# Row-tiled score products for three heads, with stages reordered, in a two-layer transformer kernel

**Profiler page.** How to read it: one execution, slowest core, us unless ns; L and a number is a source line. 1 busy time by engine, 2 the same in 40 slices (tenths; PEclk the granted TensorE clock), 3 DMA queues, 4 the chain that set the end, 5 groups by cost and what they waited for, 6 DMA issues and landing times.

```text
span 540.3 us, 12238 instructions
## 1 busy us (share of the span) xinstructions
PE 459.5 (85%) x3969; PEld 331.6 (61%) x3969; DVE 393.6 (73%) x1013; ACT 292.9 (54%) x634; POOL 176.1 (33%) x253
## 2 busy tenths in 40 slices
PE   0367787989999899988998999999999999988646
PEld 0246655865588557865687568855785578745234
DVE  1877827987688968895798778886789589843560
ACT  1421275347942885367735794388536863677053
POOL 0624403640364106520453036411651054203000
PEclk9998998999999999999999999999999999999768
DMA  8051003200420023001310032003200130000100
GB/s 257 24 183 41 2 20 110 71 3 4 130 69 4 11 60 121 18 10 48 104 47 12 21 109 69 12 1 110 87 2 11 53 116 27 12 4 16 55 3 11
DMA packets 30773, 27.94 MB, mean 52 GB/s; under 512 B 5272, under 2 KB 28024, under 8 KB 29720
## 3 DMA queue, kind: packets, MB, share of 16 engines
q1 hardware_dynamic: 29032, 24.36, 14.7%
q10 hardware_dynamic: 1712, 3.21, 1.8%
HBM read 21.04 MB, written 6.66 MB: 51 GB/s over the span
## 4 chain that ended last, share of the span: by engine, by line
PE 41%; DVE 27%; ACT 11%; issue 10%; DMA 5%; SPq 3%; POOL 2%; DVEq 0%; ACTq 0%; POOLq 0%
DVE nm L1117 11%; ACT ex L847 7%; PE pvb L597 6%; PE ring L567 5%; PE acc L691 5%; PE ring L578 4%; PE side L678 4%; PE side L680 4%; PE side L679 3%; PE side L698 3%; DVE hu L1130 2%; DMA wv<-in_wv_dram 2%; PE side L557 1%; DVE fam L966 1%; DVE fv L973 1%
## 5 line engine op out<-in xcount | busy, mean ns | idle before, releaser
L1117 DVE TENSOR_REDUCE nm<-ring 128x2 f32<-128x512 f32 x256 | 163.5, 684 | 20.8 <-PE ring L567 19.8
L847 ACT ACTIVATE ex<-ring 128x512 f32<-128x512 f32 x256 | 135.9, 611 | 30.4 <-PE ring L578 29.7
L922 POOL TENSOR_TENSOR hT<-hu,pb 128x256 f32<-128x256 f32 x128 | 94.1, 747 | 76.1 <-DVE hu L1130 53.3
L862 ACT ACTIVATE sg<-side 128x256 f32<-128x256 f32 x128 | 48.9, 382 | 101.5 <-PE side L680 101.5
L567 PE MATMUL ring<-kst,qst 128*128 128x256 f16 x512 | 90.7, 284 | 9.1 <-DMA kst<-k_d 6.0
L578 PE MATMUL ring<-qst,kst 128*128 128x256 f16 x512 | 86.5, 279 | 13.2 <-DMA qst<-m_d 4.7
L678 PE MATMUL side<-xT,wgu 128*128 128x256 f16 x256 | 70.9, 277 | 7.6 <-DVE hu L1130 6.5
L691 PE MATMUL acc<-wdn,hT 128*128 128x128 f32 x512 | 71.8, 278 | 1.9 <-POOL hT L922 1.9
L578 PEld LDWEIGHTS ring<-qst,kst 128*128 128x128 f16 x512 | 42.8, 100 | 46.2 <-ACT ex L847 15.6
L597 PE MATMUL pvb<-ex,vaug 128*32 128x256 f32 x1024 | 69.7, 385 | 1.5 <-ACT ex L847 1.4
L679 PE MATMUL side<-xT,wgu 128*128 128x256 f16 x256 | 70.5, 275 | 0.0
(11 more groups left out here) (147 smaller groups left out, 607.1 us busy)
## 6 DMA issues: line engine op xcount, KB each, us to landing
pb<-p_d SPq DMA_DIRECT2D x8, 1024.0 KB, 4.7
qst<-q_d SPq DMA_DIRECT2D x64, 52.0 KB
q_d<-qk SPq DMA_DIRECT2D x16, 192.0 KB, 2.6
kst<-k_d SPq DMA_DIRECT2D x64, 48.0 KB
wgu<-in_wgu_dram ACTq DMA_DIRECT2D x1, 2048.0 KB, 9.2
k_d<-qk SPq DMA_DIRECT2D x8, 192.0 KB, 2.4
xin<-in_x_dram SPq DMA_DIRECT2D x8, 128.0 KB, 2.1
out_dram<-xout SPq DMA_DIRECT2D x8, 128.0 KB, 1.9
```

The lines of the kernel that those rows point to most:

```text
L847: act.activation(ex[:, g, n % GRP, :, :], ring[h][:], ACT.Exp, scale=SCALE[l]).then_inc(ring_read[h], 1)
L862: act.activation(sg[:, n % HB, :], bank[:, 0:TOK], ACT.Silu, scale=1.0 / W_UP).then_inc(sg_set, 1)
L922: pool.tensor_tensor(hT[:, n % HB, :], hu[:, n % HB, :], pb[:, n // FC, :], ALU.mult).then_inc(hT_set, 1)
L1117: dve.tensor_reduce(nm[l][:, n % GRP, n // GRP, :], ring[h][:], AX_X, ALU.max, negate=True).then_inc(ring_read[h], 1)
```

**Timings so far.**

- median of 3 runs: 541.13 us (539.65 to 541.73)
- the profiled execution: its time, its span: 542.14 us, 540.3 us
- busy share of the span: PE, PEld, DVE, ACT, POOL: 85%, 61%, 73%, 54%, 33%
- `s` products (L567): 512 matmuls, idle before them 9.1 us
- `st` products (L578): 512 matmuls, idle before them 13.2 us
- maxima (L1117): 256 reductions, 163.5 us busy
- exponentials (L847): 256 activations, 135.9 us busy
- granted TensorE clock, mean: 0.975

**Computes.**

```python
xn = _layernorm(x, axis=-1)
x = x + _L0_attn_ref(xn, ...) + _L0_ffn_ref(xn, ...)
xn = _layernorm(x, axis=-1)
x = x + _L1_attn_ref(xn, ...) + _L1_ffn_ref(xn, ...)
return x

# the attention of both layers, per row and head (n = 256 tokens, d = 8)
attn = jnp.einsum('bghnd,bhsd->bghns', q, k) * scaling
attn = jax.nn.softmax(attn, axis=-1)
out = jnp.einsum('bghns,bhsd->bghnd', attn, v)
```

**Modification.** Two things. `heads_beside` cuts each unbroken run of `s` and `st` steps in TensorE's list into sets of heads on different row groups. A set whose first step is in `TILED` and that has three or four heads is computed with their matmuls interleaved, each over its own 32-row group alone; TensorE waits for all the banks of the set before the first. Every other head is computed over 128 rows as before. In a turn in the middle of the loop, `("st", 0, 8)` and `("s", 1, 14)` are each followed by a head of their own row group, so they stay single; `("st", 1, 9)` forms a set with heads 10 and 11. That set occurs in seven of the turns, and `("st", 0, 8)` with 9 and 10 in the first turn alone. The entries of `ELSEWHERE_ON` for `dve` and `pool` move steps on engines where those steps stand for no work or pass only such steps; the three for `act` go.

The list `ORDER` is moved by a few places: layer norm of layer 0 (`ln`) and the first `hqt` go to the head of the turn, the second `hqt` goes to where `v` stood ahead of `ot`, `v` of layer 0 goes behind `wo`, heads 9 to 11 of `st` go behind `xt` of layer 1, and `pv` 1 of layer 1 goes behind the `q` projections.

```diff
--- before.py
+++ after.py
@@ -77,38 +77,52 @@
 
 
 ORDER = [
-    ("s", 1, 0), ("st", 0, 0), ("s", 1, 1), ("s", 1, 2), ("st", 0, 1), ("ln", 0, 0), ("st", 0, 2), ("s", 1, 3),
-    ("st", 0, 3), ("s", 1, 4), ("st", 0, 4), ("s", 1, 5), ("st", 0, 5), ("st", 0, 6), ("la", 0, 0), ("s", 1, 6),
-    ("hqt", 1, 0), ("s", 1, 7), ("s", 1, 8), ("xt", 0, 0), ("s", 1, 9), ("pv", 0, 0), ("st", 0, 7),
-    ("s", 1, 10), ("st", 0, 8), ("s", 1, 11), ("st", 0, 9), ("s", 1, 12), ("s", 1, 13), ("hqt", 1, 1),
-    ("st", 0, 10), ("s", 1, 14), ("s", 1, 15), ("pv", 0, 1), ("st", 0, 11), ("m", 1, 0), ("st", 0, 12),
-    ("rt", 0, 0), ("st", 0, 13), ("st", 0, 14), ("st", 0, 15), ("qk", 0, 0), ("pv", 0, 2), ("pv", 0, 3),
-    ("wt", 0, 0), ("ev", 0, 0), ("v", 0, 0), ("ot", 0, 0), ("st", 1, 0), ("at", 0, 0), ("st", 1, 1),
-    ("st", 1, 2), ("st", 1, 3), ("wo", 0, 0), ("ln", 1, 0), ("st", 1, 4), ("la", 1, 0), ("st", 1, 5),
-    ("st", 1, 6), ("st", 1, 7), ("st", 1, 8), ("pv", 1, 0), ("st", 1, 9), ("st", 1, 10), ("st", 1, 11),
-    ("pt", 0, 0), ("xt", 1, 0), ("st", 1, 12), ("pv", 1, 1), ("xq", 1, 0), ("st", 1, 13), ("xq", 1, 1),
-    ("xq", 1, 2), ("q", 1, 0), ("q", 1, 1), ("xq", 1, 3), ("s", 0, 0), ("s", 0, 1), ("xqt", 1, 0), ("s", 0, 2),
...
-    ("down", 0, 10), ("moe", 0, 12), ("moe", 0, 13), ("hid", 0, 12), ("down", 0, 11), ("moe", 0, 14),
-    ("moe", 0, 15), ("hid", 0, 13), ("down", 0, 12), ("hid", 0, 14), ("down", 0, 13), ("hid", 0, 15),
-    ("hq", 1, 3), ("at", 1, 0), ("fin", 1, 0), ("down", 0, 14), ("keep", 1, 0), ("down", 0, 15),
+    ("st", 0, 0), ("hqt", 1, 0), ("ln", 0, 0), ("s", 1, 0), ("s", 1, 1), ("s", 1, 2), ("st", 0, 1),
+    ("la", 0, 0), ("st", 0, 2), ("s", 1, 3), ("st", 0, 3), ("s", 1, 4), ("xt", 0, 0), ("st", 0, 4), ("s", 1, 5),
+    ("st", 0, 5), ("s", 1, 6), ("s", 1, 7), ("s", 1, 8), ("s", 1, 9), ("st", 0, 6), ("pv", 0, 0), ("s", 1, 10),
+    ("st", 0, 7), ("s", 1, 11), ("st", 0, 8), ("s", 1, 12), ("st", 0, 9), ("s", 1, 13), ("s", 1, 14),
+    ("st", 0, 10), ("s", 1, 15), ("pv", 0, 1), ("st", 0, 11), ("m", 1, 0), ("st", 0, 12), ("rt", 0, 0),
+    ("st", 0, 13), ("st", 0, 14), ("st", 0, 15), ("qk", 0, 0), ("pv", 0, 2), ("pv", 0, 3), ("ev", 0, 0),
+    ("wt", 0, 0), ("hqt", 1, 1), ("ot", 0, 0), ("st", 1, 0), ("at", 0, 0), ("st", 1, 1), ("st", 1, 2),
+    ("wo", 0, 0), ("v", 0, 0), ("st", 1, 3), ("st", 1, 4), ("st", 1, 5), ("st", 1, 6), ("ln", 1, 0),
+    ("st", 1, 7), ("st", 1, 8), ("la", 1, 0), ("pv", 1, 0), ("pt", 0, 0), ("xt", 1, 0), ("st", 1, 9),
+    ("st", 1, 10), ("st", 1, 11), ("xq", 1, 0), ("st", 1, 12), ("xq", 1, 1), ("q", 1, 0), ("xq", 1, 2),
+    ("q", 1, 1), ("xq", 1, 3), ("s", 0, 0), ("pv", 1, 1), ("st", 1, 13), ("xqt", 1, 0), ("s", 0, 1),
+    ("s", 0, 2), ("st", 1, 14), ("st", 1, 15), ("fg", 1, 0), ("s", 0, 3), ("pv", 1, 2), ("pv", 1, 3),
...
+    ("st", 0, 8),
+    ("s", 1, 14),
+    ("st", 1, 9),
 ]
 
 
 ELSEWHERE_ON = {
-    "act": {
-        ("s", 0, 7): ("fh", 1, 1),
-        ("moe", 0, 13): ("hid", 0, 12),
-        ("st", 1, 11): ("xt", 1, 0),
+    "dve": {
+        ("q", 1, 1): ("s", 0, 3),
     },
+    "pool": {
+        ("fh", 1, 1): ("moe", 0, 0),
+        ("st", 0, 8): ("s", 1, 12),
+        ("s", 1, 9): ("s", 1, 8),
+        ("hid", 0, 4): ("down", 0, 1),
+        ("st", 1, 2): ("v", 0, 0),
+        ("s", 1, 2): ("la", 0, 0),
+        ("down", 0, 6): ("v", 1, 0),
+    },
+}
+
+
+TILED = {
+    ("st", 0, 8),
+    ("s", 1, 14),
+    ("st", 1, 9),
 }
 
 
@@ -180,6 +194,26 @@
                     self.at[kind, step] = n
                     n += takes[step[0]]
             self.count[kind] = [len(range(h, n, BANKS[kind])) for h in range(BANKS[kind])]
+
+
+def heads_beside(steps, k):
+
+
+    first = k
+    while first > 0 and steps[first - 1][0] in ("s", "st"):
+        first -= 1
+    while True:
+        beside = []
+        while (first + len(beside) < len(steps) and steps[first + len(beside)][0] in ("s", "st")
+               and steps[first + len(beside)][2] % GRP not in [head[2] % GRP for head in beside]):
+            beside.append(steps[first + len(beside)])
+        if len(beside) < 3 or beside[0] not in TILED:
+            beside = beside[:1]
+        if first == k:
+            return beside
+        first += len(beside)
+        if first > k:
+            return []
 
 
 class Section:
@@ -557,27 +591,31 @@
                     last = pe.transpose(bank[:, q * P:(q + 1) * P], src[:, q, :], ident[:])
                 last.then_inc(full, 1)
 
-            def scores(sec, l, n, b):
-                h, v = sec.unit("ring", ("s", l, n))
-                if n == 0:
-
-                    pe.wait_ge(qk_stacked[l], 128 * b + 128)
+            def head_free(sec, step):
+
+                name, l, n = step
+                h, v = sec.unit("ring", step)
+                if n == 0 and name == "s":
+
+                    pe.wait_ge(qk_stacked[l], 128 * [sec.row + 1, sec.row - 1][l] + 128)
+                elif n == 0:
+
+                    pe.wait_ge(m_stacked[l], 32 * (sec.row - l) + 32)
                 pe.wait_ge(ring_read[h], v - 1)
-                for q in range(QT):
-                    last = pe.matmul(ring[h][:, q, :], qst[l][:, n // GRP, q * P:(q + 1) * P], kst[l][:, n, :],
-                                     start=True, stop=True)
-                last.then_inc(ring_full[h], 1)
-
-            def turned_scores(sec, l, n, b):
-                h, v = sec.unit("ring", ("st", l, n))
-                if n == 0:
-
-                    pe.wait_ge(m_stacked[l], 32 * b + 32)
-                pe.wait_ge(ring_read[h], v - 1)
-                for kt in range(QT):
-                    last = pe.matmul(ring[h][:, kt, :], kst[l][:, n, kt * P:(kt + 1) * P], qst[l][:, n // GRP, :],
-                                     start=True, stop=True)
-                last.then_inc(ring_full[h], 1)
+
+            def head_tile(sec, step, t, tiled):
+
+                name, l, n = step
+                h, _ = sec.unit("ring", step)
+                at = 32 * (n % GRP)
+                rows = slice(at, at + (K_ROWS if name == "s" else Q_ROWS)) if tiled else slice(0, P)
+                q, k = qst[l][rows, n // GRP, :], kst[l][rows, n, :]
+                if name == "s":
+                    last = pe.matmul(ring[h][:, t, :], q[:, t * P:(t + 1) * P], k, start=True, stop=True)
+                else:
+                    last = pe.matmul(ring[h][:, t, :], k[:, t * P:(t + 1) * P], q, start=True, stop=True)
+                if t == QT - 1:
+                    last.then_inc(ring_full[h], 1)
 
             def heads_read(sec, steps):
 
@@ -601,7 +639,7 @@
 
             for sec in sections(pe, "pe"):
                 i = sec.row
-                for step in sec.steps:
+                for k, step in enumerate(sec.steps):
                     name, l, n = step
                     b = [i + 1, i - 1][l] if name in ("s", "m") else i - l
                     if name == "xt":
@@ -644,16 +682,19 @@
                     elif name == "xqt":
                         pe.wait_ge(xq_set, i + 1)
                         x_turned(sec, step, xq, i)
-                    elif name == "s":
-                        scores(sec, l, n, b)
+                    elif name in ("s", "st"):
+                        beside = heads_beside(sec.steps, k)
+                        for head in beside:
+                            head_free(sec, head)
+                        for t in range(QT):
+                            for head in beside:
+                                head_tile(sec, head, t, len(beside) > 1)
                     elif name == "m":
 
                         heads_read(sec, [("s", l, n) for n in range(H - BANKS["ring"], H)])
                         bank, full = claim(sec.unit("side", step))
                         pe.transpose(bank[0:H * QT, 0:P], nm[l][:].rearrange("p r s q -> p (r s q)"),
                                      ident[:]).then_inc(full, 1)
-                    elif name == "st":
-                        turned_scores(sec, l, n, b)
                     elif name == "pv":
 
                         if sec.kind == "first":
```

More of the change, by code:

```diff
@@ L79 @@
 ORDER = [
[14 rows of a table removed]
[L94 to L98, removed]
@@ L99 @@
-    ("down", 0, 7), ("hid", 0, 11), ("ot", 1, 0), ("m", 0, 0), ("down", 0, 8), ("down", 0, 9), ("hq", 1, 2),
-    ("down", 0, 10), ("moe", 0, 12), ("moe", 0, 13), ("hid", 0, 12), ("down", 0, 11), ("moe", 0, 14),
-    ("moe", 0, 15), ("hid", 0, 13), ("down", 0, 12), ("hid", 0, 14), ("down", 0, 13), ("hid", 0, 15),
-    ("hq", 1, 3), ("at", 1, 0), ("fin", 1, 0), ("down", 0, 14), ("keep", 1, 0), ("down", 0, 15),
[13 rows of a table added]
+    ("moe", 0, 0), ("hid", 0, 0), ("s", 0, 7), ("moe", 0, 1), ("hid", 0, 1), ("s", 0, 8), ("moe", 0, 2),
@@ new lines @@
+    ("s", 0, 9), ("moe", 0, 3), ("hid", 0, 2), ("hid", 0, 3), ("s", 0, 10), ("down", 0, 0), ("s", 0, 11),
+    ("moe", 0, 4), ("moe", 0, 5), ("hid", 0, 4), ("s", 0, 12), ("down", 0, 1), ("hid", 0, 5), ("s", 0, 13),
```

(15 more changed lines are left out.)

**After the run.** Change in run time: +0.81%.

The changed kernel takes 545.61 us (543.62 to 546.80, median of 11 runs) against 541.22 us (539.36 to 542.29) for the kernel before beside it: ratio 1.0081, 95% interval 1.0065 to 1.0097. It is slower by 4.4 us. The profiled execution took 546.01 us, its span is 544.2 us. (In the diff above, the last three added lines within `ORDER` are the entries of `TILED`, shown there a second time; `ORDER` does not hold them. The list of moves given there is not whole: `fin` also goes behind `down` 14 at the turn's end, `la` and `xt` of layer 0 go ahead by several steps, and some steps of the experts and of layer 1's projections change places.)

A forecast was written before the change was run, and what follows sets the result against it. Within each turn the bound was taken to pass from VectorE's maxima to ScalarE's exponentials, then TensorE from about 256 us. Sum: 541.1 - 2.1 (set) - 1.0 (moves) = 538.0 us, range 532 to 543 us.

The forecast's parts named there:

- moves at the turn's start: At the turn's head, hqt fills a little of TensorE's 1.00 us wait, but VectorE bounds there: buys nothing by itself.
- The projected gain in the middle of the turn: Value projection behind wo, earlier layer 1 projections, less heads 9 to 11 leaving: 0.15 us per turn net, 1 us total.
- The old place of these heads: From about 256 us on TensorE runs without a gap, so work taken from it there shortens the turn.
- The term of the interleaved set: Heads 9 to 11, layer 1, interleaved: at most 0.44 us per turn, 0.3 us counted, 2.1 us in all.
- The rival named in the prediction: Set waits for three banks, holding up projections, about 0.5 us per turn: 544.5 us; slower by over 0.5%, chance 0.18.

**Why the prediction was wrong.**

The change was forecast to save 3 us, to 538.0 us in a range up to 543 us, and cost 4.4 us. A turn, one pass of the loop over rows, took 58.69 us instead of 58.01 us. What the runs showed, step by step:

- **The main cause is the new order, not the interleaved heads.** With the new order and no head interleaved the kernel took 544.99 us (ratio 1.0078, interval 1.0054 to 1.0102), as slow as with both; with the heads interleaved in the old order it took 540.09 us (0.9983, 0.9968 to 0.9998). The new order was run with its new placements for single engines (`ELSEWHERE_ON`); what those alone do is open.
- **The step that failed most: moves at the turn's start were priced at nothing, since VectorE bounds that stretch and TensorE has time over.** The bound was right and the conclusion wrong. VectorE works there without a hole, sixteen maxima with the layer norm's steps between them, so whatever delays their first member or opens a hole between two of them adds to the turn. With the steps ahead of the maxima's transpose and the place of `fin` as before, and all else as changed, a turn fell from 58.69 us to 58.21 us (58.01 us before the change) and the kernel took 542.50 us (1.0034, 1.0018 to 1.0050). That is the larger part of the loss.
- **Within the start it is several small delays.** `fin`, which the change also puts behind `down` 14, starts the output addition 0.12 us later, and with it the row. A hole in the row of maxima, 0.83 us from one start to the next instead of 0.60 us, adds 0.23 us where the old row had a hole of 0.06 us; it stands at the first maximum whose product follows the sixteen `pv` 0 matmuls, 1.00 us of TensorE's time. With these two the last maximum starts 0.32 us later (15.26 us instead of 14.94 us into the turn; 0.12 + 0.17 = 0.29 us are accounted for), and the transpose of the maxima follows it by another 0.14 us more: 0.46 us. Before the change that transpose started 0.13 us after the last maximum had ended, now 0.27 us, and the products ahead of it on TensorE start 0.53 us later in the turn; that TensorE is what delays it is read from the trace, and no run isolates it. The delays replace one another: when `s` 10 was put ahead of `pv` 0, the hole came one maximum later, again behind `pv` 0, and larger (0.92 us from start to start); when only the norm went back, the transposes of hqt opened one of their own (2.05 us instead of 1.89 us for three maxima). With the first hqt put back a turn got 0.06 us back, with `fin` and `s` 10 put ahead 0.07 us, with the layer norm put back 0.17 us, with all of the start and `fin` 0.48 us.
- **The projected gain in the middle of the turn was a loss.** The prediction named it, heads 9 to 11 leave a stretch with time over, and then let the earlier projections outweigh it, 0.15 us gained per turn. With only these heads moved behind xt, interleaved, in the kernel before, a turn took 0.39 us more and the kernel 543.83 us (1.0047, 1.0027 to 1.0066). In the changed kernel with the start put back a turn is only 0.20 us above the one before the change, so the other moves of the middle seem to give back about half; which of them do was not shown (a run with the middle alone put back took 548.45 us by collisions of its own).
- **The old place of these heads was taken for a stretch that TensorE bounds.** The prediction had TensorE without a gap from there on, with every product taken away a gain. But next behind the heads comes the transpose xt, which waits for the layer norm: with the heads gone from ahead of it TensorE stood idle for 0.39 us, and xt started 27.41 us into the turn instead of 27.52 us. At most 0.1 us was to be had there.
- **The term of the interleaved set was mis-sized: 0.44 us at most, 0.3 us counted, 0.05 us measured.** The six products do run three at a time, in two slots of 0.11 us. But TensorE lost 0.1 us between the last 128-row product and the first 26-row one (0.205 us from start to start instead of 0.109 us) and 0.09 us on the way back (0.200 us instead of 0.109 us), so 0.66 us became 0.42 us, not 0.22 us. Of the 0.24 us all but 0.05 us were then lost behind it: the first projection starts only 0.16 us earlier, as it now waits for ScalarE's copy of xt's result and not for TensorE, and takes 0.53 us to the next instead of 0.44 us. The Trainium skill, "TensorEngine Tiling (Array Packing)", section Key Properties, says "Changing tiling mode (not just tile) drains the TensorE"; the trace agrees, with those 0.1 us at each change of mode.
- **The rival named in the prediction (the set waits for its three banks and the saving is lost, 544.5 us) landed near the time for the wrong reason.** In the changed kernel no idle time for a bank stands before the set; in its old place it waited 0.17 us and the kernel was no slower. It was luck, then: 0.5 us of waiting in seven turns (541.1 + 3.5 = 544.6 us) is near the 4.4 us that other delays cost. The Trainium skill, "TensorEngine Tiling (Array Packing)", section PSUM Bottleneck, says that the copy out of PSUM may become the bottleneck after a fourfold speedup of TensorE; in this kernel, with three heads at a time, that wait was not what cost time.

**What to carry to other kernels.**

Find for each stretch of a turn which engine has no gap, and price a move by what it does to that engine's row: "the other engine has time over" makes its work free only if its products still arrive before the packed engine asks for each of them. A move from a stretch that waits on a latency chain (here the layer norm ahead of xt) into a packed one costs the moved work in full, even if that work has just been made cheaper. And when several steps move at once, time them by groups of steps: put back one by one they hid one another here.

**What the runs showed of the hardware that was not expected.**

In the changed kernel interleaved products on different 32-row groups start 3 to 4 ns apart (259.326, 259.330 and 259.333 us), so a three-head set costs one head's two slots of 0.113 us; but each change between 128-row and 26-row products costs 0.09 to 0.10 us, nearly as much as one matmul of 256 columns takes (0.11 us). The same pause, 0.202 us from start to start instead of 0.109 us, stands ahead of the `pv` products, which use 32 columns each, in the kernel before. With TensorE at 1.2 GHz for 3.4 us of one turn instead of 2.4 GHz, that turn took 1.33 us more (59.96 us against 58.63 us, in the run with the first hqt put back).
